# Turning the second group's early sums by themselves, copying the tail sums, and loading all of h for the residual

## What was changed

Four things, all around group 1. (1) PE turns `y_t[:, 1]` (the early sums of all four chunks) onto the rows in four transposing matmuls of its own, at the sixth piece of `FIRST`. (2) Each half's tail sum is then only copied from PSUM to `last_t`, no longer added to the early sum: the low half by ACT ahead of the cast of the third piece of `HIGH_HALF`, where DVE had made the sum ahead of its rest of that piece; the high half by DVE at the end. (3) The separate, turned load of h for the high half (`h_t`, 128 KB, issued after all pieces) and the DVE operation that adds it (`add_h`) are gone. (4) The load of `h` early in the queue grows from 384 KB to 512 KB, the DVE operation that makes the residual from 768 to 1024 columns, and the high half's rows are laid from `residual` and not from `own`.

```diff
--- before.py
+++ after.py
@@ -139,13 +139,14 @@
 VAR_AT = [LOW + 7, HIGH + 6]
 LAST_T_AT = HIGH + 2
 TURN_AT = [LOW + 5, HIGH + 4]
+EARLY_TURN_AT = X_TO + 5
 
 
 UNITS = [(0, 0, C), (1, 0, PART), (1, PART, C)]
 VARS = [1, 1, PART]
 
 
-def build(nc, adj, x_own, x_late, h, h_turned, out):
+def build(nc, adj, x_own, x_late, h, out):
     fp32, fp32r = mybir.dt.float32, mybir.dt.float32r
     ACT = mybir.ActivationFunctionType
 
@@ -171,10 +172,8 @@
         direct = [sbuf(f"direct_{n}", [P, blocks * P]) for n, (_, _, blocks) in enumerate(DIRECTS)]
         identity = sbuf("identity", [P, P])
         lift = sbuf("lift", [P, P])
-        residual = sbuf("residual", [P, (C + PART) * F])
-        h_t = sbuf("h_t", [P, HALF])
+        residual = sbuf("residual", [P, G * C * F])
         y_t = sbuf("y_t", [P, G, W])
-        with_h_t = sbuf("with_h_t", [P, HALF])
         last_t = sbuf("last_t", [P, W])
         centered = sbuf("centered", [P, PART * F])
         normed = sbuf("normed", [P, G, C * F])
@@ -204,14 +203,13 @@
 
         landed = {load: sem(f"{load[0]}_landed_{load[1]}") for load in LOADS}
         h_landed = sem("h_landed")
-        h_t_landed = sem("h_t_landed")
         direct_landed = [sem(f"direct_landed_{n}") for n in range(len(DIRECTS))]
         head_ready = sem("head_ready")
         rest_ready = sem("rest_ready")
         piece_used = sem("piece_used")
         residual_ready = sem("residual_ready")
         y_t_ready = [sem(f"y_t_ready_{g}") for g in range(G)]
-        with_h_t_ready = sem("with_h_t_ready")
+        low_t_ready = sem("low_t_ready")
         last_t_ready = sem("last_t_ready")
         rows_ready = [sem(f"rows_ready_{u}") for u in range(2)]
         chunk_ready = [sem(f"chunk_ready_{c}") for c in range(PART, C)]
@@ -295,7 +293,6 @@
                 sp.dma_start(raw_of(load), source).then_inc(landed[load], 16)
                 if load == ("adj", H_BEFORE - 1):
                     sp.dma_start(residual[:, :], h).then_inc(h_landed, 16)
-            sp.dma_start(h_t[:, :], h_turned).then_inc(h_t_landed, 16)
             for n, (_, _, blocks) in enumerate(DIRECTS):
                 source = adj[DIRECT_ENDS[n] - P * P * blocks:DIRECT_ENDS[n]].rearrange("(p w) -> p w", p=P)
                 sp.dma_start(direct[n][:, :], source).then_inc(direct_landed[n], 16)
@@ -373,6 +370,11 @@
 
                 act.wait_ge(piece_used, LAST_OF[g] + 1)
                 nc.scalar.copy(y_t[:, g, :], acc[g][:, :]).then_inc(y_t_ready[g], 1)
+
+            def copy_low_tail():
+
+                act.wait_ge(piece_used, END_OF_HALF[0] + 1)
+                nc.scalar.copy(last_t[:, 0:HALF], tail[0][:, 0:HALF]).then_inc(low_t_ready, 1)
 
             def make_half_std(u):
                 g = UNITS[u][0]
@@ -398,6 +400,8 @@
                     for g in range(G):
                         if i == COPY_AT[g]:
                             copy_acc(g)
+                    if i == LAST_T_AT:
+                        copy_low_tail()
 
                 act.wait_ge(landed[load_of(step)], 16)
                 if what == "adj" and HEAD_OVER[i] >= 0:
@@ -423,30 +427,13 @@
 
                 dve.wait_ge(h_landed, 16)
                 nc.vector.scalar_tensor_tensor(out=residual[:, :], in0=residual[:, :], scalar=ALPHA,
-                                               in1=own[:, 0:(C + PART) * F],
+                                               in1=own[:, :],
                                                op0=ALU.mult, op1=ALU.add).then_inc(residual_ready, 1)
 
-            def make_first_last_t():
-
-                dve.wait_ge(y_t_ready[1], 1)
-                dve.wait_ge(piece_used, END_OF_HALF[0] + 1)
-                nc.vector.tensor_tensor(last_t[:, 0:HALF], tail[0][:, 0:HALF], y_t[:, 1, 0:HALF],
-                                        ALU.add).then_inc(last_t_ready, 1)
-
-            def add_h():
-
-                dve.wait_ge(h_t_landed, 16)
-                dve.wait_ge(y_t_ready[1], 1)
-                nc.vector.scalar_tensor_tensor(out=with_h_t[:, :], in0=h_t[:, :], scalar=ALPHA / KEEP,
-                                               in1=y_t[:, 1, HALF:W], op0=ALU.mult,
-                                               op1=ALU.add).then_inc(with_h_t_ready, 1)
-
-            def make_second_last_t():
-
-                dve.wait_ge(with_h_t_ready, 1)
+            def copy_high_tail():
+
                 dve.wait_ge(piece_used, END_OF_HALF[1] + 1)
-                nc.vector.tensor_tensor(last_t[:, HALF:W], tail[1][:, 0:HALF], with_h_t[:, :],
-                                        ALU.add).then_inc(last_t_ready, 1)
+                nc.vector.tensor_copy(last_t[:, HALF:W], tail[1][:, 0:HALF]).then_inc(last_t_ready, 1)
 
             def make_stats(g, c):
                 nc.vector.bn_stats(stats[:, g, c, :], rows_of(g, c)).then_inc(stats_ready, 1)
@@ -490,8 +477,6 @@
                 if what == "adj":
                     if i == RESIDUAL_AT:
                         make_residual()
-                    if i == LAST_T_AT:
-                        make_first_last_t()
                     for u in range(2):
                         if i == VAR_AT[u]:
                             make_unit_var(u)
@@ -504,8 +489,7 @@
                 nc.vector.tensor_tensor(rest_of(step), raw_part(step), head_of(step).bitcast(fp32),
                                         ALU.subtract).then_inc(rest_ready, 1)
 
-            add_h()
-            make_second_last_t()
+            copy_high_tail()
 
             dve.wait_ge(chunk_ready[0], 1)
             make_stats(1, PART)
@@ -595,7 +579,7 @@
                 nc.tensor.matmul(rows[1][:, 0:PART * F], lift[:, :], residual[:, C * F:(C + PART) * F],
                                  start=True, stop=False)
                 for c in range(PART, C):
-                    nc.tensor.matmul(rows_of(1, c), lift[:, :], own[:, (C + c) * F:(C + c + 1) * F],
+                    nc.tensor.matmul(rows_of(1, c), lift[:, :], residual[:, (C + c) * F:(C + c + 1) * F],
                                      start=True, stop=False)
 
             def turn(g, c, source, closes):
@@ -622,9 +606,14 @@
                     for c in range(C):
                         last = turn(0, c, y_t[:, 0, :], c == C - 1)
                     last.then_inc(rows_ready[0], 1)
+                if i == EARLY_TURN_AT:
+
+                    pe.wait_ge(y_t_ready[1], 1)
+                    for c in range(C):
+                        turn(1, c, y_t[:, 1, :], False)
                 if i == TURN_AT[1]:
 
-                    pe.wait_ge(last_t_ready, 1)
+                    pe.wait_ge(low_t_ready, 1)
                     for c in range(PART):
                         last = turn(1, c, last_t, c == PART - 1)
                     last.then_inc(rows_ready[1], 1)
@@ -639,7 +628,7 @@
             multiply_rests(len(PIECES) - 1)
             multiply_direct(0)
 
-            pe.wait_ge(last_t_ready, 2)
+            pe.wait_ge(last_t_ready, 1)
             turn(1, PART, last_t, True).then_inc(chunk_ready[0], 1)
             turn(1, PART + 1, last_t, False)
             multiply_direct(1)
@@ -677,8 +666,7 @@
             "adj": np.concatenate(pieces),
             "x_own": np.ascontiguousarray(x_blocks[:, :OWN].reshape(P, -1)),
             "x_late": np.ascontiguousarray(x_blocks[:, LATE_FROM:].reshape(P, -1)),
-            "h": np.ascontiguousarray(h_blocks[core].transpose(1, 0, 2).reshape(P, -1)[:, :(C + PART) * F]),
-            "h_turned": np.ascontiguousarray(h_blocks[core, 1].reshape(P, C, F)[:, PART:].transpose(2, 1, 0).reshape(F, HALF)),
+            "h": np.ascontiguousarray(h_blocks[core].transpose(1, 0, 2).reshape(P, -1)),
         })
     nc = bacc.Bacc("TRN2", target_bir_lowering=False, num_devices=1)
     fp32 = mybir.dt.float32
```

## The program it belongs to

```python
def reference(x, adj, h):          # x, h: 8192 x 128; adj: 8192 x 8192, fp32
    ALPHA = 0.1
    y = x + (1.0 - ALPHA) * (adj @ x) + ALPHA * h
    m = jnp.mean(y, axis=-1, keepdims=True)
    v = jnp.var(y, axis=-1, keepdims=True)
    return (y - m) / jnp.sqrt(v + 1e-5)
```

## Baseline

| | |
|---|---|
| time, median of 3 runs | 132.81 us (132.5 to 132.83) |
| profiled execution's span, slowest core (core 3) | 130.2 us |
| spans of the 8 cores | 128.5 to 130.2 us |
| PE busy | 101.6 us (78%) |
| DVE busy | 89.7 us (69%) |
| ACT busy | 77.3 us (59%) |
| DMA, mean | 299 GB/s, 38.88 MB |

### Profiler output for the unedited kernel

The page is one execution under the profiler, slowest core; times in us unless marked ns, Lnnn a source line. Parts: engine busy times, 40 slices in busy tenths (PEclk is TensorE's granted clock), DMA queues, the critical chain, the costliest instruction groups (busy, mean ns, idle before and its releaser), DMA issues.

```text
span 130.2 us, 1417 instructions; the slowest of 8 cores (128.5 to 130.2 us)
## 1 busy us (share of the span) xinstructions
PE 101.6 (78%) x488; PEld 81.0 (62%) x488; DVE 89.7 (69%) x93; ACT 77.3 (59%) x79; POOL 10.1 (8%) x26
## 2 busy tenths in 40 slices
PE   0009499759375999999398789989789999999960
PEld 0007268546144888788275668866457789999960
DVE  0027269459255979976586779988668779999962
ACT  4053755191629188646664686858657388685941
POOL 3000000000000000000000000000000002924800
PEclk9999959999996899999999999999999999999998
DMA  2999999999999999999999999999999999999221
GB/s 49 172 311 330 351 322 337 328 333 345 343 326 311 325 348 292 362 299 352 326 340 321 340 325 350 340 345 298 343 327 311 367 342 284 317 284 294 88 103 63
DMA packets 9366, 38.88 MB, mean 299 GB/s; under 512 B 1040, under 2 KB 1936, under 8 KB 7184
## 3 DMA queue, kind: packets, MB, share of 16 engines
q1 hardware_dynamic: 9360, 38.80, 91.7%
HBM read 38.27 MB, written 0.52 MB: 298 GB/s over the span
## 4 chain that ended last, share of the span: by engine, by line
DMA 47%; PE 33%; ACT 10%; SPq 4%; DVE 3%; issue 1%; ACTq 0%; DVEq 0%
DMA raw<-adj 47%; PE acc L560 17%; PE tail L560 14%; ACT head L406 9%; SPq L295 4%; DVE rest L504 2%; PE rows L611 1%; PE rows_first L602 0%; ACT normed L417 0%; DVE centered L523 0%; DVE stats L452 0%; PE rows L602 0%; PE rows_low L602 0%; DVE mean_var L457 0%; DVE rstd L486 0%
## 5 line engine op out<-in xcount | busy, mean ns | idle before, releaser
L504 DVE TENSOR_TENSOR rest<-raw,head 128x512 fp32r<-128x512 f32 (+4 forms) x60 | 78.7, 1337 | 29.5 <-ACT head L406 23.9
L406 ACT CAST head<-raw 128x512 fp32r<-128x512 f32 (+4 forms) x60 | 66.9, 1141 | 42.1 <-DMA raw<-adj 26.1
L560 PE MATMUL acc<-head 128*128 128x512 f32 x56 | 17.0, 427 | 10.6 <-ACT head L406 10.4
L560 PEld LDWEIGHTS acc<-head 128*128 128x128 f32 x56 | 10.3, 197 | 15.7 <-ACT head L406 14.0
L560 PE MATMUL acc<-head,rest 128*128 128x512 f32 x56 | 17.8, 399 | 0.0
L560 PE MATMUL acc<-rest,head 128*128 128x512 f32 x56 | 17.5, 394 | 0.0
L560 PE MATMUL acc<-head,own_head 128*128 128x512 f32 x16 | 6.7, 507 | 11.5 <-ACT head L406 11.5
L560 PE MATMUL tail<-head,late_head 128*128 128x256 f32 x52 | 14.4, 298 | 0.2
L560 PE MATMUL tail<-head,late_rest 128*128 128x256 f32 x52 | 13.6, 282 | 0.0
L560 PE MATMUL acc<-head,late_head 128*128 128x512 f32 x28 | 11.5, 410 | 2.0 <-ACT head L406 1.9
L560 PEld LDWEIGHTS acc<-head,rest 128*128 128x128 f32 x56 | 10.8, 193 | 2.5
(11 more groups left out here) (65 smaller groups left out, 70.3 us busy)
## 6 DMA issues: line engine op xcount, KB each, us to landing
raw<-adj SPq DMA_DIRECT2D x14, 1152.0 KB, 17.8
raw<-adj SPq DMA_DIRECT2D x25, 512.0 KB, 19.1
raw<-adj SPq DMA_DIRECT2D x3, 1024.0 KB, 14.0
raw<-adj SPq DMA_DIRECT2D x7, 256.0 KB, 16.6
raw<-x_late SPq DMA_DIRECT2D x3, 512.0 KB, 18.2
own<-x_own SPq DMA_DIRECT2D x2, 256.0 KB, 8.7
residual<-h SPq DMA_DIRECT2D x1, 384.0 KB, 22.3
last_x<-x_late SPq DMA_DIRECT2D x1, 256.0 KB, 17.4
```

Source lines behind the costliest of these rows:

```text
L406: nc.scalar.copy(head_of(step), raw_part(step)).then_inc(head_ready, 1)
L504: nc.vector.tensor_tensor(rest_of(step), raw_part(step), head_of(step).bitcast(fp32), ALU.subtract).then_inc(rest_ready, 1)
L560: last = nc.tensor.matmul(bank, x_part(i, first + j), ring[:, at + cols.start:at + cols.stop], start=opens, stop=closes and ends)
```

## Expected

The prediction took the matrix load and TensorE, running almost level in the last third, to bound the kernel. With 0 gained and 0.4 us lost to two overlapping delays, 132.81 became 133.2 us, range 132.6 to 133.8.

## On the chip

New time over old: 1.0045, so close to no change.

The changed kernel is slower: 133.32 us against 132.83 us for the kernel before, medians of 22 runs each; the ratio is 1.0045 with a 95% interval of 1.0026 to 1.0064, that is +0.60 us (0.35 to 0.85). The medians are over all executions and the ratio over the fast ones of each kernel, so the medians differ by a little less, 0.49 us.

A forecast was written before the change was run, and what follows sets the result against it.

The forecast's parts named there:

- a load delay: Matrix pieces behind the moved 128 KB of h: each later piece lands 0.37 to 0.46 us later.
- a stall of PE: At the cast begun at 115.09 us: ACT's copy, 0.35 to 0.45 us, goes ahead, so PE stalls about 0.4 us.
- the overlap: PE's stall at ACT's copy is absorbed in the last pieces' later landing; the two delays do not add.
- PE's wait at 120.52 us: Kernel before, near the end: PE had waited for a head cast from a late piece, so still felt the loads.
- The sum of 0.4 us: Whole kernel: 0 gained and 0.4 us lost, from 132.81 to 133.2 us.
- What was said to bring nothing: High half's copy on DVE, hidden under PE's direct products, and four early turns where PE waits for loads: 0 counted.
- The way to a faster kernel: Last third: PE's backlog swallows the later landing, sums leave VectorE, rests come sooner; 132.3 us; chance of faster 0.13.

## Afterwards

### Why the prediction came out right in its time and wrong in one step

**The forecast** was 133.2 us, slower by 0.4 us, from a load delay and a stall of PE of about 0.4 us each that were said to overlap. The kernel took 133.32 us, 0.60 us (0.35 to 0.85) more than before. The time and the direction held; 0.4 us lies inside the measured interval. The close hit is partly luck: had the two parts been added, the forecast would have been 133.6 us, and the measured time lies between the two.

**The main cause is the moved load.** The 128 KB of h that lay behind the last piece of the matrix are now ahead of most of the pieces. With this edit alone the kernel took 1.0032 times the time of before (1.0007 to 1.0057), and with 384 KB more in the same place 1.0086 times (1.0057 to 1.0115), 0.0029 for each 128 KB. With everything of the change but ACT's copy (DVE made it) the ratio was 1.0040 (1.0009 to 1.0070), as large as the changed kernel's 1.0040 on the same chip; with the load put back as well, it was 0.9983 (0.9959 to 1.0007). The wider load also makes DVE's operation for the residual longer, 1.22 us in place of 0.95 us; the kernel with 384 KB more leaves that at 0.95 us and loses as much per 128 KB, so the longer operation isn't the cause. The forecast had priced the delay as 131 KB over the 351 to 283 GB/s that the windows show, 0.37 to 0.46 us; the mean span of the cores rose by 0.39 us with the load alone and by 0.47 us per 128 KB with the further 384 KB. The price by bytes over the measured rate was right, and the traces fit the reason given for it: the DMA engines of the slowest core show a busy share of 0.96 or more in every 5 us from 75 to 120 us in the profile before, and ACT's casts waited there for loads of the matrix 21 times, 13.1 us in all, and for a place in the ring once, 0.4 us. So little leaves room to catch up on the way, though the bytes in all are the same; and what is taken away at the end lies where the page shows 88 to 103 GB/s, a queue with room to spare.

**ACT's copy does stall PE, by the size forecast.** ACT's copy of the low half's sum, set ahead of the cast of the third piece of the high half, was forecast to hold PE up by about 0.4 us. In the trace of the changed kernel's slowest core ACT waits until PE has closed the low half's sum, copies it in 0.37 us, and casts the third piece only then; PE goes on 0.43 us late, where it was 0.06 us late before. DVE could hold this operation without harm (with DVE's copies, the early turns and the loads of before the mean core span moved by -0.01 us): in the program PE needs a piece's rest only after the next piece's heads, while the head is needed at once. The stall is real: with the loads of before, three copies in place of one took PE's wait from 0.26 to 0.81 us, the mean core span from 0.36 to 0.96 us above the kernel before, and the ratio from 1.0019 to 1.0055. (These two ran on different chips, each beside the kernel before.)

The Trainium skill, page "TensorE: Matmul & The Clock Gate", section "Architectural detail: the array is 16× 32×32, not 1× 128×128", says that ACT's and DVE's queues are strictly first in, first out. The traces agree: the cast did not pass the copy that waited for PE (ACT idle 0.55 us ahead of the copy at 115.85 us), and with three copies in its way it began 0.79 us behind the first of them, where it began 0.27 us behind the single one.

**The step that failed is the overlap.** The forecast said that the stall would be absorbed in the later landing of the last pieces. In the trace of the changed kernel PE works behind the stall without a hole to the end of the products (12 matmuls, two turns and 50 matmuls, from 116.79 to 124.70 us), and ACT's copy lies in the chain of waits of all eight cores, so no late piece absorbs it there. Over the mean of the cores the two costs add: +0.35 us with the load moved, +0.73 us with ACT's copy too, and +0.36 us with ACT's copy and the loads of before. The forecast had taken PE's wait at 120.52 us in the kernel before, 0.17 us, as a sign that PE still felt the loads; but the cast that ended it had itself waited for PE to free a place in the ring, and not for a load:

```profile
119.85 2.59 ACT L406 CAST head<-raw 128x512 fp32r<-128x512 f32 x5 [0.35 <-PE tail L560]
```

So on this core there was no wait for a load that late in which a stall could hide. Two faster cores of the same execution did have PE waiting for a head whose load was late, 0.27 and 0.50 us near 114 us, so a stall can hide on some cores, though the mean over all shows no such gain. The sum of 0.4 us was too small for a typical core, whose loss is 0.73 us. For the slowest core, whose time is the metric, 0.4 us isn't excluded (0.60 us, 0.35 to 0.85), and the time shows no cost of the copy beside the load: 1.0040 with it and without it on one chip, and 1.0045 and 1.0049 on two others. Whether the slowest core is really spared the second cost stays open. The intervals leave room for a good part of it, and the single executions speak against it: from the first turn of group 0 to the end the slowest core took 23.6 us in both traces of the changed kernel, and 22.6 and 23.0 us with the load moved and the copy on DVE, and in these last two traces PE had no wait for a late piece in that stretch.

**What was said to bring nothing brought nothing.** The copy of the high half on DVE took 0.42 us, as the addition had, at a place that PE's direct products (the eight untransformed matmuls behind the last sum, 1.06 us) cover. The four early turns of group 1's early sums cost nothing: behind them PE waits for a head (0.42 us for its weights' load), and with turns and DVE's copies alone, loads as before, the ratio was 0.998 (0.9958 to 1.0003) and 0.9983 (0.9959 to 1.0007) on two chips. A small gain in this is not shown: the mean core span moved by -0.01 (0.09) and -0.07 (0.07) us, in brackets the standard errors. The way to a faster kernel that the forecast named, a backlog that swallows the later landing, did not come about: with 384 KB more ahead of the pieces the mean span rose by 1.42 us, three times the cost of 128 KB.

### What to carry to other kernels

Where, as here, the DMA engines are busy nearly to the end (0.96 or more) and the casts wait for loads, a load's place in the queue has a price: its bytes over the measured rate, 0.39 to 0.47 us for 128 KB, paid by everything behind it. A small load that is needed late then belongs behind the pieces, even if that costs one more operation on an engine that has time. Before an operation that waits for PE is put on another engine, look at what stands behind it in that engine's program and how soon PE needs it: here the cast was needed at once, the subtraction only one piece later. And price a stall by making it larger, and by the mean of the cores beside the time of the slowest: ACT's copy cost 0.39 us in the mean, with a standard error of 0.08, and couldn't be told from nothing in the time beside the moved load. Two delays overlap only where a wait is seen in which the one can hide.

### What the runs showed beyond that

A plain copy of 128x256 from PSUM took DVE as long as adding two operands of that size, 0.42 us against 0.41 and 0.42 us, and ACT 0.37 us; dropping the addition saves DVE nothing. In the kernel with three copies in a row ACT's copies start about 0.26 us apart (the first at 113.67, the third at 114.20, the cast behind them at 114.46), so the price of one more in a row is 0.26 us and not its 0.37 us. Page "Perfetto Trace Analysis" of the Trainium skill, section "Optimizing Scalar/DVE Operations", says that a profiled duration holds a write acknowledgement that overlaps with the next instruction. These rows agree in direction: a copy's 0.37 us stands against 0.26 us from start to start.
